# Warp stage: VectorE's work redistributed over thirteen steps, normalisation one unit earlier, y hats in four pieces

## What was changed

The normalisation of a unit's input leaves `prep` and becomes `norm`, run in the last two steps of the unit two units ahead. The hidden layer and the flow move to steps 0 and 1 of a unit, the transposition to step 4, and `PREP_QUOTA` spreads the slices anew. The y differences and their hats are cut into four pieces of 3, 3, 3 and 4 steps, where there were two of 6 and 7; ScalarE finishes the last two pieces within the unit that uses them. The weights of the gathered neighbours are formed in step 1 of the unit itself (`weights`), and the count of far displacements is taken at the end of the unit before. `combine` is sliced 3, 2 where it was 1, 2, 2.

```diff
-        HIDDEN_AT, FLOW_AT, TRANSPOSES_AT, TURN_AT, COUNT_AT = 2, 3, 4, 6, STEPS_U - 1
-        RELU_AT, HATS_AT = 3, STEPS_U - 2
-        FINISH_AT = 7
-        PREP_QUOTA = (2, 0, 0, 0, 1, 2, 2, 1, 3, 2, 3, 2, 2) + (0,) * (STEPS_U - 13)
-        COMBINE_QUOTA = (1, 2, 2) + (0,) * (STEPS_U - 3)
+        HIDDEN_AT, FLOW_AT, TRANSPOSES_AT, TURN_AT, COUNT_AT = 0, 1, 3, 4, STEPS_U - 1
+        RELU_AT, FINISH_AT = 1, 6
+        PREP_QUOTA = (0, 0, 1, 1, 2, 2, 1, 2, 1, 1, 2, 2, 3)
+        COMBINE_QUOTA = (3, 2) + (0,) * (STEPS_U - 2)
+        NORM_AT = (STEPS_U - 2, STEPS_U - 1)
...
-        HY_PARTS = ((0, HALF), (HALF, STEPS_U))
+        HY_PARTS = ((0, 3), (3, 6), (6, 9), (9, STEPS_U))
...
+            def norm(b, pair, par, k):
+                m = b * UNITS + 2 * pair + k
+                tx = pair % TX
+                dve.wait_ge(w_loaded[2 * par + k], 16 * (b * (PAIRS // 2) + pair // 2 + 1))
+                mean, rstd = normalised(b, k, tx)
+                wait(dve, flow_done, m)
+                dve.tensor_tensor(w_u[:, :, :], w_in[:, 2 * par + k], mean, ALU.subtract).then_inc(w_u_centred, 1)
+                yield
+                dve.wait_ge(w_u_centred, m + 1)
+                dve.tensor_tensor(w_u[:, :, :], w_u[:, :, :], rstd, ALU.mult).then_inc(w_u_ready, 1)
+                yield
...
             def prep(b, pair, par, k):
...
-                dve.wait_ge(w_loaded[2 * par + k], 16 * (b * (PAIRS // 2) + pair // 2 + 1))
-                mean, rstd = normalised(b, k, tx)
-                yield from ch.later(dve.tensor_tensor(w_u[:, :, :], w_in[:, 2 * par + k], mean, ALU.subtract))
-                dve.tensor_tensor(w_u[:, :, :], w_u[:, :, :], rstd, ALU.mult).then_inc(w_u_ready, 1)
-                yield
...
                 y_diff(0)
+                yield
+                y_diff(1)
...
-                y_diff(1)
+                y_diff(2)
...
+                y_diff(3)
...
+            def weights(k):
                 for dy, wy in enumerate((comp, frac)):
                     for dx, wx in enumerate((comp, frac)):
                         dve.tensor_tensor(wts[:, k, :, :, dy, dx], wy[:, :, 0, :], wx[:, :, 1, :], ALU.mult)
-                    yield
...
             def warp_unit(b, pair, par, k, last=False):
...
+                scaled = iter(()) if no_more else norm(b, pair + 1, 1 - par, k)
...
-                    if i == 0:
-                        take_count(m, k)
-                        if k == 0 and not (isinstance(pair, int) and pair + 2 >= PAIRS):
-                            offsets(b, pair + 2, par)
+                    if i == 0 and k == 0 and not (isinstance(pair, int) and pair + 2 >= PAIRS):
+                        offsets(b, pair + 2, par)
+                    if i == 1:
+                        weights(k)
...
+                    if i in NORM_AT:
+                        next(scaled, None)
+                if not last:
+                    take_count(m + 1, 1 - k)
                 add_up(STEPS_U - 1)
...
             def warp_unit(b, pair, par, k, last=False):            # ScalarE
...
-                    if q == HATS_AT and not last:
-                        y_abs(b, then, k_then, 0)
-                    if q == HATS_AT + 1 and not last:
-                        y_relu(b, then, k_then, 0)
-                        y_abs(b, then, k_then, 1)
+                    if q in (0, 2):
+                        y_relu(b, pair, k, 2 + q // 2)
+                    if not last:
+                        if q in (8, 10):
+                            y_abs(b, then, k_then, (q - 8) // 2)
+                        if q in (9, 11):
+                            y_relu(b, then, k_then, (q - 9) // 2)
+                        if q in (11, 12):
+                            y_abs(b, then, k_then, q - 9)
...
-                else:
-                    y_relu(b, then, k_then, 1)
```

More of the change, by code:

```diff
@@ L75, in preact_attention_warp_kernel @@
     STEPS_U = WW // 2
-    HALF = STEPS_U // 2
     LEAD, SLOTS = 3, 4
@@ L316, in preact_attention_warp_kernel @@
         v_loaded = [sem(f"v_loaded{k}") for k in range(2)]
+        w_u_centred = sem("w_u_centred")
         w_u_ready = sem("w_u_ready")
@@ L369, in preact_attention_warp_kernel @@
         N_VSTORES = [3 * (H // VR // 2) + 3 * n for n in AGAINS]
-        ATT_LINKS, TABLE_LINKS, PREP_LINKS, STATS_LINKS = 9, 2, 22, (9, 5)
+        ATT_LINKS, TABLE_LINKS, PREP_LINKS, STATS_LINKS = 9, 2, 21, (9, 5)
         REFETCH_LINKS = 38 * UB
@@ L1099, in prep @@
                 dve.tensor_copy(idx[:, k], idx_f[:, :, :]).then_inc(idx_ready, 1)
+                assert ch.n == PREP_LINKS, ch.n
+            def weights(k):
                 for dy, wy in enumerate((comp, frac)):
@@ L1102, in prep @@
                         dve.tensor_tensor(wts[:, k, :, :, dy, dx], wy[:, :, 0, :], wx[:, :, 1, :], ALU.mult)
-                    yield
-                assert ch.n == PREP_LINKS, ch.n
             def take_count(m, k):
@@ L1112, in warp_begin @@
                 find_centres(b)
+                for _ in norm(b, 0, 0, 0):
+                    pass
                 for _ in prep(b, 0, 0, 0):
+                    pass
+                take_count(b * UNITS, 0)
+                for _ in norm(b, 0, 0, 1):
                     pass
@@ L1135, in warp_unit @@
                 steps = iter(()) if last else prep(b, *after(pair, par, k))
+                no_more = isinstance(pair, int) and 2 * pair + k + 2 >= UNITS
+                scaled = iter(()) if no_more else norm(b, pair + 1, 1 - par, k)
                 ends = iter(()) if first else combine(b, prior[0], prior[2])
@@ L1144, in warp_unit @@
                 for i in range(STEPS_U):
-                    for part in (0, 1):
-                        if i == HY_PARTS[part][0]:
-                            dve.wait_ge(hy_ready, 2 * m + part + 1)
+                    for part, (lo, _) in enumerate(HY_PARTS):
+                        if i == lo:
+                            dve.wait_ge(hy_ready, len(HY_PARTS) * m + part + 1)
                     dve.wait_ge(window_done, m * STEPS_U + i + 1)
@@ L1514, in y_abs @@
                 m = b * UNITS + 2 * pair + k
-                act.wait_ge(hy_diff, 2 * m + part + 1)
+                act.wait_ge(hy_diff, len(HY_PARTS) * m + part + 1)
                 both = hats_y(k, part).rearrange("p e y -> p (e y)")
@@ L1520, in y_relu @@
                 m = b * UNITS + 2 * pair + k
-                act.wait_ge(hy_chain, 2 * m + part + 1)
+                act.wait_ge(hy_chain, len(HY_PARTS) * m + part + 1)
                 both = hats_y(k, part).rearrange("p e y -> p (e y)")
@@ L1531, in warp_begin @@
                     hats_x(b, 0, 0, 0, i)
-                for part in (0, 1):
+                for part in range(len(HY_PARTS)):
                     y_abs(b, 0, 0, part)
```

## The program it belongs to

```python
x = x + _L0_conv_ref(_gn(x), ..., 16)          # banded attention, band 16
x = x + _L1_conv_ref(_gn(x), ...)              # the warp:
    hmid  = relu(_conv1x1(u, w_f1, b_f1))      # 128 channels
    flow  = _conv1x1(hmid, w_f2, b_f2)         # a displacement (x, y) for each of 32 heads and pixels
    value = _conv1x1(u, w_v, b_v)              # 4 channels a head
    grid  = _base_grid(H, W)[None] + flow
    out   = _periodic_bilinear(value, grid)    # four neighbours, weighted, wrapped at the edges
```

## Baseline

| | before |
|---|---|
| median of 3 runs | 17251.01 us (17153.6 to 17336.45) |
| profiled execution, its own time | 17288.81 us |
| its span in the profile | 17287.0 us |
| mean granted TensorE clock | 0.831 of full speed |
| busy: PE, PEld | 13901.4 us (80%), 11880.8 us (69%) |
| busy: DVE, ACT, POOL | 11777.7 us (68%), 10100.9 us (58%), 6476.8 us (37%) |
| chain that ended last, by engine | PE 51%, DVE 21%, issue 11%, DMA 8%, ACT 4% |
| costliest line of that chain | L1381, 22% |

### Its profile

The page is one execution under the profiler, slowest core; times in us unless marked ns, Lnnn a source line. Parts: engine busy times, 40 slices in busy tenths (PEclk is TensorE's granted clock), DMA queues, the critical chain, the costliest instruction groups (busy, mean ns, idle before and its releaser), DMA issues.

```text
span 17287.0 us, 295298 instructions
## 1 busy us (share of the span) xinstructions
PE 13901.4 (80%) x88040; PEld 11880.8 (69%) x89128; DVE 11777.7 (68%) x27890; ACT 10100.9 (58%) x15115; POOL 6476.8 (37%) x6527
## 2 busy tenths in 40 slices
PE   5777775779999999999677777746983999999998
PEld 3555554768887888888555555546872778778777
DVE  5444446567888888888844444454772888888888
ACT  2333331167788778777533333301772888887887
POOL 0000000045666666666400000000566666666666
PEclk8888886578899889888888888855886899998998
DMA  2000004622222222222300000055221222222222
GB/s 100 25 25 25 25 25 135 171 66 51 53 56 56 52 54 55 54 53 53 111 24 25 25 25 25 25 187 140 50 52 19 54 56 56 56 55 53 57 55 47
DMA packets 2188064, 1010.94 MB, mean 58 GB/s; under 512 B 1337680, under 2 KB 2160976, under 8 KB 2177744
## 3 DMA queue, kind: packets, MB, share of 16 engines
q1 hardware_dynamic: 1843408, 885.60, 18.3%
q0 software_dynamic: 203264, 51.59, 3.0%
q10 hardware_dynamic: 139264, 50.36, 1.1%
HBM read 716.19 MB, written 270.81 MB: 57 GB/s over the span
## 4 chain that ended last, share of the span: by engine, by line
PE 51%; DVE 21%; issue 11%; DMA 8%; ACT 4%; SPq 3%; POOL 2%; DVEq 1%; ACTq 0%; POOLq 0%
PE banks L1381 22%; PE banks L1232 8%; DVE warped L1140 5%; PE banks L1368 5%; DMA space<-in_x 5%; DVE space L1152 4%; PE banks L1281 3%; PE banks L1273 3%; PE banks L1227 3%; PE bank L1311 2%; DVE space L1062 2%; DMA neighbour_table<-entries 2%; SPq L579 2%; PE banks L1217 2%; DMA space<-x_scratch 1%
## 5 line engine op out<-in xcount | busy, mean ns | idle before, releaser
L761 POOL DMA_INDIRECT near<-neighbour_table,idx x6144 | 6226.7, 1013 | 10686.1 <-issue 8876.1
L1381 PEld LDWEIGHTS banks<-space 128*128 128x128 f32 x53248 | 7119.3, 209 | 1398.7 <-issue 927.4
L1381 PE MATMUL banks<-space 128*128 128x80 f32 x53248 | 7044.9, 290 | 675.9 <-DVE space L1152 566.3
L1543 ACT ACTIVATE space<-banks,cell 128x1024 f32<-128x1024 f32 x3328 | 3698.1, 1111 | 1828.4 <-PE banks L1368 1736.3
L1152 DVE TENSOR_TENSOR space<-banks,space 128x640 f32<-128x640 f32 x3328 | 2729.0, 820 | 1910.1 <-PE banks L1381 1834.4
L1552 ACT ACTIVATE space<-space 128x1024 f32<-128x1024 f32 x3328 | 3488.7, 1048 | 0.0
L1140 DVE TENSOR_REDUCE warped<-space 128x32 f32<-128x640 f32 x3328 | 2689.6, 808 | 0.0
L1368 PE MATMUL banks<-parts_of,selector 128*128 128x512 bf16 x5568 | 1911.2, 411 | 261.8 <-issue 200.1
L1232 PE MATMUL banks<-space,win 128*128 128x256 f32 x4096 | 1410.8, 506 | 321.6 <-ACT space L1444 321.6
L1463 ACT ACTIVATE space<-space,nmax 128x160 f32<-128x160 f32 x2048 | 852.5, 420 | 1083.5 <-DVE nmax L868 1070.1
L1232 PEld LDWEIGHTS banks<-space,win 128*128 128x128 f32 x4096 | 1030.0, 259 | 611.6 <-ACT space L1444 421.7
(11 more groups left out here) (190 smaller groups left out, 15936.6 us busy)
## 6 DMA issues: line engine op xcount, KB each, us to landing
space<-window_table SPq DMA_DIRECT2D x3328, 96.0 KB
near<-neighbour_table,idx POOLq DMA_INDIRECT x6144
window_table<-space SPq DMA_DIRECT2D x40, 1664.0 KB, 14.5
space<-in_x SPq DMA_DIRECT2D x32, 2048.0 KB, 7.5
space<-in_x SPq DMA_DIRECT2D x256, 256.0 KB, 2.7
x_scratch<-space SPq DMA_DIRECT2D x256, 256.0 KB, 2.2
space<-x_scratch SPq DMA_DIRECT2D x32, 2048.0 KB, 7.4
space<-x_scratch SPq DMA_DIRECT2D x128, 512.0 KB, 3.5
```

The costliest lines, as they stand in the source:

```text
L761: pool.indirect_dma_start(near[:, k, u, h, :], None, tables[b], bass.IndirectOffsetOnAxis(idx[:, k, u, h:h + 1], 0)).then_inc(gathered[b][ ...
L1381: ins = nc.tensor.matmul(dst[:, u // 2, at:at + QR * CI], hats[:, j, u * P:(u + 1) * P], win_v[:, par, 2 * i + j, row:row + QR * CI], star ...
L1543: nc.scalar.activation(hats_of(par, k, i).rearrange("p j i -> p (j i)"), pair_bank[0][:, :, :].rearrange("p j i -> p (j i)"), ACT.Abs, bia ...
```

## Expected

VectorE was taken as the bound, with a 32.4 us floor: 33.2 us at full clock plus 1.0 us of clock falls made 34.2 for 38.4 us a unit. Over 256 units that saves about 1080 us: 16170 us, between 15800 and 16900.

## On the chip

New time over old: 1.1237, so slower.

The changed kernel takes 19398.85 us (median of 4 runs, 19394.69 to 19407.79) against 17283.45 us before (17153.6 to 17336.45): the ratio is 1.1237, with a 95% interval of 1.1171 to 1.1303. It is slower by 2115 us. The profiled execution took 19396.94 us, its span is 19395.0 us, and the mean granted clock went from 0.831 to 0.74.

The account below looks back on a forecast made before the run.

Parts of the forecast that it names:

- the full-clock unit took 34.1 us: Warp before the change: a unit at full clock takes 34.1 us from one displacement to the next, VectorE fullest at 31.9 us.
- clock falls after TensorE's idle time: Late in the unit, TensorE waits for VectorE's bunched preparation and its clock halves; falls cost 4.3 us a unit on average.
- TensorE's waits spread thinly: Warp units: with VectorE's load levelled, most clock falls should stay out, leaving 1.0 of 4.3 us a unit.
- the early start of the chain: Within each warp unit: the chain to the displacement starts two steps earlier; no cost was reckoned for it.
- The cost of the added pieces: Y differences and hats: two more VectorE pieces cost 0.5 us a unit, four more ScalarE pieces an estimated 1 us.
- The named way to slower: Step 0's combination waits for GpSimd's gathers, each second unit falls to half clock: 17580 us; slower by over 1%: 0.07.
- The forecast's 33.2 us for a unit at full clock: Warp after the change: 32.4 us floor on VectorE plus some waits gives 33.2 us, 0.9 less than before.
- the falls that stay: Warp after the change: clock falls still cost 1.0 us a unit, making the mean unit 34.2 us.

## Looking back

### Why the prediction was wrong

The forecast was 16170 us, between 15800 and 16900 us, and faster with a chance of 0.84. Measured were 19398.85 us, a ratio of 1.1237 (1.1171 to 1.1303).

**The main cause.** The change put ScalarE's Abs of the first y piece two steps too early in ScalarE's program. ScalarE's program makes the x hats three windows ahead, so ScalarE comes to a step of its own earlier than VectorE comes to the same step. Before, VectorE wrote the first piece after step 8 and ScalarE took it up at its step 11, three apart, which just sufficed: in 3000 us of the warp it waited 12.7 us in all. After the change VectorE writes it after step 7 and ScalarE wants it at its step 8. It waits 3.7 us in every unit (945.9 us in 256 units), its x hats stand behind that, and TensorE stands idle for 3.5 us, in which its clock falls from full to half for some 25 us. The mean granted clock in the warp fell from 0.89 to 0.73 and a unit went from 38.4 to 46.6 us.

Four runs show it from all sides. With the y hats alone moved two steps later on ScalarE the kernel took 17047.21 us. With two y pieces at their old places and the rest of the change it took 16814.29 us. With the kernel before altered in nothing but ScalarE's y hats, two steps earlier, it took 20334.7 us. And with ScalarE's wait left standing, but TensorE given 3.6 us of useless matmuls to do meanwhile, it took 17145.03 us at a clock of 0.99. That last run divides the loss: the wait cost through the clock. 8.8 us a unit (46.6 less 37.8) came back with the clock, more than the whole 8.2 us that a unit had lost. The wait's own length is still in it: that run's units at full clock take 37.0 us on average, where those of the kernel with both orders put right, told below, take 33.2 us.

The Trainium skill, on the page "TensorE: Matmul & The Clock Gate" (Part 1: The HAM clock gate), says that the slow clock is TensorE's default and that its own activity releases it. The run with the useless matmuls agrees: the same wait on ScalarE, TensorE filled, and 0.99 instead of 0.73. The Trainium skill, in the table of specifications at the head of the same page, calls the instruction queues of ScalarE, VectorE and GpSimd strictly first in, first out. The trace agrees: in one unit of the changed kernel the rows for the next x hats were replicated at 5096.3 us, and ScalarE took them up at 5100.45 us, behind the Abs that waited.

**Point by point.**

- That the full-clock unit took 34.1 us and that clock falls after TensorE's idle time made up the rest to 38.4 us: right. In 3000 us of the warp 48 units at full clock took 34.2 us on average, and the 30 that a fall touched 45.1 us. The measured outcome is that mechanism with the sign turned: every unit of the changed kernel has a fall.
- That VectorE's work would be level and so "TensorE's waits spread thinly": this is the step that failed. The forecast added up how full each engine is and looked for the wait of TensorE on VectorE. It did not lay ScalarE's new positions beside VectorE's. The old order was in the diff with the new one: Abs at step 11 became Abs at step 8, while the difference moved only from the end of step 8 to the end of step 7. A wait that comes from the order of one engine's program does not show in any sum of busy times: ScalarE was busy 31.0 us a unit before and 31.4 us after. The levelling itself did what was forecast: with both orders put right TensorE's windows waited 17.0 us in 3000 us for VectorE, and 172.1 us before.
- That the early start of the chain costs nothing (the forecast gave it no term): wrong as well, though hidden behind the first cost. TensorE's hidden layer after the first window waits for what VectorE does last in the unit before. With the y hats put right this wait was 281 us in 3000 us; with the hidden layer one window later it was gone, and the kernel took 16519.46 us. In the changed kernel itself, where TensorE runs late at half clock, it does not appear.
- The cost of the added pieces: right for VectorE, half for ScalarE. Over the whole kernel VectorE's busy time went from 11777.7 to 11913.1 us, 0.53 us for each of the 256 units where 0.5 us was forecast; ScalarE's from 10100.9 to 10232.5 us, 0.51 us where 1 us was forecast.
- The named way to slower, a wait of the combination for GpSimd's gathers: it did not happen. No wait for them is in the list of waits of the changed kernel, and GpSimd itself waited longer for VectorE's indices, 1053 us of 3000 for 560 before.

With both orders put right, that is with ScalarE's y hats two steps later and the hidden layer one window later, two thirds of the forecast gain were reached: 16519.46 us, a ratio of 0.9584 (0.9531 to 0.9637), 731 us where 1080 were forecast, inside the forecast range. A unit takes 35.4 us for the 34.2 that were reckoned. The forecast's 33.2 us for a unit at full clock came out: 64 of 84 units took 33.2 us on average. What it had too small is the rest, the falls that stay: 2.2 us a unit where it kept 1.0. They lie in every fourth unit, each with a stretch of 3.0 to 4.5 us in which TensorE stood idle for nothing that the profile shows; levelling VectorE's work left these standing, and their cause stays open.

### What to carry to other kernels

Where several in-order engines run some steps ahead of one another, write down for each handed-over piece the step that makes it and the step that takes it, each on its own engine's count, and compare the distance before and after; here three steps sufficed and one did not. Cutting work into pieces and moving its producer does not help if the consumer is moved further than the producer. And a short idle stretch of TensorE has two prices, its own length and the clock after it, so a new wait of 3.7 us in a unit of 38 us cost 8.2 us here, more than twice its length.

### What the hardware showed that was not expected

Useless work made a kernel faster: 16 matmuls a unit, 3.62 us of TensorE time, took 2254 us off the changed kernel, because they lay where it would have been idle. And the clock came back late: in one unit of the changed kernel TensorE was busy for 19.78 of the 20 us from 5104 to 5124 us and the granted clock was 0.50 throughout, so the wait of 3.5 us was paid over the following 25 us. It does not always come back that late: with ScalarE's y hats two steps later the clock record has nearly as many falls, 65 in the 79 units, but each only 3 to 10 us long, and the mean clock is 0.93 for 0.73. What decides how long a fall lasts was not tried.
